# Rotary projection: queries and keys by even and odd places, half as many products, the sum of the two terms on VectorE

## The edit

Queries and keys are projected once, with weights `wp` in which the even places of all 16 heads stand in the first 128 columns and the odd places in the other 128 (ScalarE copies them so). Rotation then swaps the two halves of the result: the sine product of half c reads half 1 - c of the same PSUM tile, and the sign sits in the first half of the sine table. Queries and keys have a PSUM tile each, `ps_q[0]` and `ps_q[1]`. VectorE writes the cosine products into `F`, the sine products into `turned`, and adds them itself; GpSimd's addition is gone. Cosine and sine are loaded by even and odd rows, the sine in this stage and not ahead of it. The parts are stored by one transfer for each half in place of one for both, so there are twice as many.

```diff
--- before.py
+++ after.py
@@ -1371,9 +1371,17 @@
 
 def rotary_weights(raw):
 
+
     w2 = raw.w2[:, :, :].rearrange("p m d -> p (m d)")
-    return [(raw.w1[:, :, 0:3 * D], raw.a["qkv_wT"].rearrange("(c p) n -> p c n", p=P)),
-            (w2[:, 0:T], raw.a["cos"]), (w2[:, T:2 * T], raw.a["sin"])]
+    return [(raw.w1[:, :, 0:3 * D], raw.a["qkv_wT"].rearrange("(c p) n -> p c n", p=P))] + [
+        (w2[half * 64:(half + 1) * 64, odd * T:(odd + 1) * T], by_place(raw.a["cos"], odd))
+        for odd in range(2) for half in range(2)]
+
+
+def by_place(table, odd):
+
+
+    return table.rearrange("(n two) t -> two n t", two=2)[odd]
 
 
 class Rounded:
@@ -1727,7 +1735,7 @@
     def scalar_first(self, act, g):
         s = g % 2
         if g >= 2:
-            act.wait_ge(self.written[s], 16 * 2 * PARTS * (g // 2))
+            act.wait_ge(self.written[s], 16 * 4 * PARTS * (g // 2))
             act.wait_ge(self.glob, START + PARTS * g)
         for which in range(2):
             act.wait_ge(self.f_ok, START + 2 * g + which + 1)
@@ -1763,39 +1771,47 @@
 
     def sync(self, sp, g):
         s, b, h = g % 2, g // 2, g % 2
-        rows = lambda t, n: t[b * D:(b + 1) * D, n, h * GT:(h + 1) * GT].rearrange("(c p) t -> p c t", p=P)
+
+        def out(t, n, lo, tile, w):
+            rows = t[b * D:(b + 1) * D, n, lo:lo + w].rearrange("(h c i) t -> c h i t", c=DC, i=HD // 2)
+            for c in range(DC):
+                sp.dma_start(rows[c], tile[:, c, 0:w]).then_inc(self.written[s], 16)
         for n, done in enumerate((self.first, self.second, self.third)):
             sp.wait_ge(done, START + 2 * g + 1)
-            sp.dma_start(rows(self.qparts, n), self.q[n][s][:, :, :]).then_inc(self.written[s], 16)
+            out(self.qparts, n, h * GT, self.q[n][s], GT)
         for n in range(PARTS):
             sp.wait_ge(self.glob, START + PARTS * g + n + 1)
-            w = G * KBLK + h * NGL
-            to = self.kparts[b * D:(b + 1) * D, n, h * G * KBLK:h * G * KBLK + w].rearrange("(c p) t -> p c t", p=P)
-            sp.dma_start(to, self.k[n][s][:, :, 0:w]).then_inc(self.written[s], 16)
+            out(self.kparts, n, h * G * KBLK, self.k[n][s], G * KBLK + h * NGL)
 
     def all_written(self, sp):
         for s in range(2):
-            sp.wait_ge(self.written[s], 16 * 2 * PARTS * (NG // 2))
+            sp.wait_ge(self.written[s], 16 * 4 * PARTS * (NG // 2))
 
 
 def project_rotary(nc, ph, X, ident, raw, qparts, kparts, V):
 
     hT = ph.sb("hT", [P, 2, DC, GT])
-    (w, _), (cos, _), (sin, _) = rotary_weights(raw)
-    wr = ph.sb("wr", [P, DC, 2 * D])
-    AB = ph.sb("AB", [P, 2, 2, DC, GT])
+    w = raw.w1[:, :, 0:3 * D]
+    loaded = 16 * len(rotary_weights(raw))
+    cos = raw.w2[:, :, :].rearrange("p m d -> p (m d)").rearrange("p (c t) -> p c t", c=DC)
+    sin = ph.sb("sin", [P, DC, T])
+    wp = ph.sb("wp", [P, DC, 2, DC, P])
+    turned = ph.sb("turned", [P, 2, DC, GT])
     ps_t = ph.ps("ps_t", [P, DC, GT])
-    ps_q, ps_r = ph.ps("ps_q", [P, DC, GT]), ph.ps("ps_r", [P, DC, GT])
+    ps_q = [ph.ps(f"ps_{n}", [P, DC, GT]) for n in "qk"]
     ps_v = ph.ps("ps_v", [P, 2, D])
     ln = LayerNorm(ph, X, ident, hT, ps_t)
     split = SplitBlocks(ph, qparts, kparts)
-    consts, r_mm, ab_ok = ph.sem("consts"), ph.sem("r_mm"), ph.sem("ab_ok")
+    sin_in = ph.dma_sem("sin_in")
+    wp_ok, sin_ok, q_mm, ab_ok = ph.sem("wp_ok"), ph.sem("sin_ok"), ph.sem("q_mm"), ph.sem("ab_ok")
     v_mm, v_ok = ph.sem("v_mm"), ph.sem("v_ok")
 
     with nc.Block() as block:
         @block.sync
         def _(sp):
             ph.start(sp)
+            load_once(sp, sin_in, [(sin[half * 64:(half + 1) * 64, odd, :], by_place(raw.a["sin"], odd))
+                                   for odd in range(2) for half in range(2)])
             for g in range(NG):
                 split.sync(sp, g)
             split.all_written(sp)
@@ -1808,15 +1824,8 @@
             ln.pool(pool, 0)
             ln.pool(pool, 1)
             for g in range(NG):
-                h = g % 2
                 if g < NG - 2:
                     ln.pool(pool, g + 2)
-                for s in range(2):
-                    if g >= 2 and s == 0:
-                        pool.wait_ge(split.rest, START + 2 * (g - 1))
-                    pool.wait_ge(ab_ok, START + (2 * g + s + 1) * DC)
-                    nc.gpsimd.tensor_tensor(split.F[h][:, s, :, :], AB[:, s, 0, :, :], AB[:, s, 1, :, :],
-                                            ALU.add).then_inc(split.f_ok, 1)
                 if g:
                     split.pool(pool, g - 1)
             split.pool(pool, NG - 1)
@@ -1824,32 +1833,50 @@
         @block.vector
         def _(dve):
             ln.vector(dve, 0)
-            dve.wait_ge(raw.next_in, 16 * 3)
-            pair = lambda t: t[:, :, 0:2 * D].rearrange("p c (n two) -> p c n two", two=2)
-            nc.vector.tensor_scalar(pair(wr)[:, :, :, 0], pair(w)[:, :, :, 1], -1.0, None, ALU.mult).then_inc(consts, 1)
-            nc.vector.tensor_copy(pair(wr)[:, :, :, 1], pair(w)[:, :, :, 0]).then_inc(consts, 1)
             ln.vector(dve, 1)
+            dve.wait_ge(raw.next_in, loaded)
+            dve.wait_ge(sin_ok, START + 1)
+
+            def products(g, s):
+
+                h, u = g % 2, 2 * g + s
+                now = slice(h * GT, (h + 1) * GT)
+                dve.wait_ge(q_mm, START + u + 1)
+                dve.wait_ge(split.rest, START + 2 * (g - 1))
+                dve.wait_ge(split.f_ok, START + u - 1)
+                for c in range(DC):
+                    nc.vector.tensor_tensor(split.F[h][:, s, c, :], ps_q[s][:, c, :], cos[:, c, now], ALU.mult)
+                for c in range(DC):
+                    i = nc.vector.tensor_tensor(turned[:, s, c, :], ps_q[s][:, 1 - c, :], sin[:, c, now], ALU.mult)
+                i.then_inc(ab_ok, 1)
+
+            def total(g, s):
+                dve.wait_ge(ab_ok, START + 2 * g + s + 1)
+                F = split.F[g % 2][:, s, :, :]
+                nc.vector.tensor_tensor(F, F, turned[:, s, :, :], ALU.add).then_inc(split.f_ok, 1)
             for g in range(NG):
-                h = g % 2
-                now = lambda t: t[:, h * GT:(h + 1) * GT]
                 if g < NG - 2:
                     ln.vector_moments(dve, g + 2)
-                for s in range(2):
-                    dve.wait_ge(split.f_ok, START + 2 * g + s - 1)
-                    for c in range(DC):
-                        dve.wait_ge(r_mm, START + (2 * g + s) * DC + c + 1)
-                        nc.vector.tensor_tensor(AB[:, s, 0, c, :], ps_q[:, c, :], now(cos), ALU.mult)
-                        nc.vector.tensor_tensor(AB[:, s, 1, c, :], ps_r[:, c, :], now(sin), ALU.mult
-                                                ).then_inc(ab_ok, 1)
-                    if s == 0 and g:
-                        split.vector(dve, g - 1)
+                products(g, 0)
+                if g:
+                    split.vector(dve, g - 1)
+                total(g, 0)
+                products(g, 1)
                 if g < NG - 2:
                     ln.vector_rows(dve, g + 2)
+                total(g, 1)
             split.vector(dve, NG - 1)
 
         @block.scalar
         def _(act):
+            act.wait_ge(raw.next_in, loaded)
+            for odd in range(2):
+                nc.scalar.copy(wp[:, :, :, odd, :],
+                               w[:, :, 0:2 * D].rearrange("p c (s n two) -> p c s n two", s=2, two=2)[:, :, :, :, odd]
+                               ).then_inc(wp_ok, 1)
             ln.scalar(act, 0, 0)
+            act.wait_ge(sin_in, 64)
+            nc.scalar.mul(sin[:, 0, :], sin[:, 0, :], -1.0).then_inc(sin_ok, 1)
             for g in range(NG):
                 b, h = g // 2, g % 2
                 if g < NG - 1:
@@ -1866,22 +1893,19 @@
 
         @block.tensor
         def _(pe):
-            keep_dense(nc, ident, ps_r[:, 0, :], 5)
+            keep_dense(nc, ident, ps_q[1][:, 0, :], 5)
             ln.tensor(pe, 0)
-            pe.wait_ge(raw.next_in, 16 * 3)
-            pe.wait_ge(consts, START + 2)
+            pe.wait_ge(wp_ok, START + 2)
             for g in range(NG):
                 h = g % 2
                 pe.wait_ge(ln.hTok, START + (g + 1) * DC)
                 for s in range(2):
+                    pe.wait_ge(ab_ok, START + 2 * (g - 1) + s + 1)
                     for c in range(DC):
-
-                        pe.wait_ge(ab_ok, START + (2 * g + s - 1) * DC + c + 1)
-                        for out, weight in ((ps_q, w), (ps_r, wr)):
-                            for k in range(DC):
-                                i = nc.tensor.matmul(out[:, c, :], weight[:, k, s * D + c * P:s * D + (c + 1) * P],
-                                                     hT[:, h, k, :], start=(k == 0), stop=(k == DC - 1))
-                        i.then_inc(r_mm, 1)
+                        for k in range(DC):
+                            i = nc.tensor.matmul(ps_q[s][:, c, :], wp[:, k, s, c, :], hT[:, h, k, :],
```

(2 more changed lines are left out.)

## The computation

```python
def rotate_half(x):
    x1 = x[..., ::2]
    x2 = x[..., 1::2]
    return jnp.stack((-x2, x1), axis=-1).reshape(x.shape)

def rope_cos_sin(seq_len, dtype=jnp.float32):
    inv_freq = 1.0 / ROPE_BASE ** (jnp.arange(0, HEAD_DIM, 2, dtype=jnp.float32) / HEAD_DIM)
    pos = jnp.arange(seq_len, dtype=jnp.float32)
    freqs = jnp.outer(pos, inv_freq)
    emb = jnp.concatenate([freqs, freqs], -1)
    return (jnp.cos(emb)[None, None].astype(dtype), jnp.sin(emb)[None, None].astype(dtype))
...
qkv = x @ qkv_w.T
qkv = qkv.reshape(B, S, 3, HEADS, HEAD_DIM)
qkv = jnp.transpose(qkv, (2, 0, 3, 1, 4))
q, k, v = (qkv[0], qkv[1], qkv[2])
cos, sin = rope_cos_sin(S, x.dtype)
q = q * cos + rotate_half(q) * sin
k = k * cos + rotate_half(k) * sin
mask = block_mask(S)
scores = jnp.einsum('bhqd,bhkd->bhqk', q, k) * scale
```

## The kernel as it stood

| | before |
|---|---|
| median of 3 executions | 3219.25 us (3217.22 to 3224.27) |
| profiled execution | 3232.8 us, span 3231.0 us |
| busy over the span | PE 87%, DVE 60%, ACT 48%, POOL 31% |
| 2305 to 2325 us, in the middle of the walk | PE busy 19.25 of 20 us, DVE 18.94, ACT 7.01, POOL 12.57; granted clock 1.00 |
| 2365 to 2385 us, near the end of the walk | PE busy 19.25 of 20 us, DVE 10.41, ACT 5.41, POOL 10.62; granted clock 1.00 |
| waits in the stage, largest first | POOL for DVE's products 59.1 us; ACT for PE's value products 42.5 us; DVE for PE's rotated products 28.5 us |

### Its profile

How to read it: one execution, slowest core, us unless ns; L and a number is a source line. 1 busy time by engine, 2 the same in 40 slices (tenths; PEclk the granted TensorE clock), 3 DMA queues, 4 the chain that set the end, 5 groups by cost and what they waited for, 6 DMA issues and landing times. The chain is left out here.

```text
span 3231.0 us, 47958 instructions
## 1 busy us (share of the span) xinstructions
PE 2816.2 (87%) x15738; PEld 1704.0 (53%) x15785; DVE 1946.9 (60%) x4265; ACT 1535.6 (48%) x2917; POOL 1005.1 (31%) x1402
## 2 busy tenths in 40 slices
PE   8699999999995399997884599996968998988879
PEld 3244444444443298985552489894534554534444
DVE  7668788888827744443657644444956663527852
ACT  4257777777751245453111254542324665245544
POOL 4322222222201145452101244543564443110112
PEclk9679999999997699998996799998988999998889
DMA  8622222222123144433003244423233442200001
GB/s 296 219 60 63 80 66 73 72 65 80 53 73 131 46 92 87 96 71 67 0 0 131 61 84 98 88 50 91 80 105 96 108 108 70 65 1 1 0 7 46
DMA packets 183894, 248.74 MB, mean 77 GB/s; under 512 B 40040, under 2 KB 128872, under 8 KB 183680
## 3 DMA queue, kind: packets, MB, share of 16 engines
q1 hardware_dynamic: 151904, 211.07, 21.8%
q0 software_dynamic: 30720, 33.98, 6.6%
q10 hardware_dynamic: 1056, 1.02, 0.1%
HBM read 153.44 MB, written 90.92 MB: 76 GB/s over the span
## 5 line engine op out<-in xcount | busy, mean ns | idle before, releaser
L2030 DVE CUSTOM_DVE_ANT_0 s0Ah_SD<-s0Ah_ps_s,s0Ah_table 128x1024 f32<-128x1024 f32 x512 | 607.2, 1222 | 157.7 <-PE s0Ah_ps_s L2088 157.7
L2054 ACT ACTIVATE s0Ah_PM<-s0Ah_ps_x 128x512 f32<-128x512 f32 x1024 | 531.1, 601 | 193.4 <-PE s0Ah_ps_x L2113 101.8
L2088 PE MATMUL s0Ah_ps_s<-s0Ah_plus_k,s0Ah_plus_q 48*128 48x512 f32 x1024 | 425.9, 480 | 25.5 <-DMA s0Ah_plus_k<-s0A_parts 21.6
L2010 POOL TENSOR_TENSOR s0Ah_DG<-s0Ah_SD,s0Ah_mx 128x128 f32<-128x128 f32 x512 | 205.0, 400 | 555.1 <-DVE s0Ah_mx L2030 555.1
L2088 PEld LDWEIGHTS s0Ah_ps_s<-s0Ah_plus_k,s0Ah_plus_q 48*128 48x128 f32 x1024 | 168.6, 195 | 276.0 <-DVE s0Ah_mx L2030 178.5
L2133 PE MATMUL s0Ah_ps_v<-s0Ah_PM,s0A_V 128*17 128x512 f32 x2048 | 274.5, 608 | 0.0
L2113 PE MATMUL s0Ah_ps_x<-s0Ah_plus_q,s0Ah_plus_k 50*128 50x512 f32 (+3 forms) x640 | 238.8, 390 | 0.0
L2308 DVE CUSTOM_DVE_ANT_0 s4Ch_SD<-s4Ch_ps_s,s4Ch_table 128x264 f32<-128x264 f32 x448 | 168.2, 429 | 92.2 <-PE s4Ch_ps_s L2389 89.7
L2113 PE MATMUL s0Ah_ps_x<-s0Ah_minus_q,s0Ah_minus_k 50*128 50x512 f32 (+3 forms) x640 | 221.0, 393 | 0.0
L2337 ACT ACTIVATE s4Ch_PM<-s4Ch_ps_x 128x512 f32<-128x512 f32 (+1 forms) x256 | 131.2, 564 | 123.0 <-PE s4Ch_ps_x L2416 122.9
L2122 PE MATMUL s0Ah_ps_x<-top_ident,s0Ah_DG 128*128 128x128 f32 x512 | 169.9, 332 | 0.0
(11 more groups left out here) (453 smaller groups left out, 6718.0 us busy)
## 6 DMA issues: line engine op xcount, KB each, us to landing
s1W_raw_w<-in_L_ffn_w SPq DMA_DIRECT2D x16, 1024.0 KB
s3W_raw_w<-in_L_ffn_w SPq DMA_DIRECT2D x16, 1024.0 KB
s0A_parts<-s0Ap_sp_top SPq DMA_DIRECT2D x24, 512.0 KB
s0A_parts<-s0Ap_sp_rest SPq DMA_DIRECT2D x24, 512.0 KB
s0Ah_plus_q<-s0A_parts SPq DMA_DIRECT2D x64, 128.0 KB, 2.7
s0Ah_plus_k<-s0A_parts SPq DMA_DIRECT2D x64, 128.0 KB, 3.1
s0Ah_minus_q<-s0A_parts SPq DMA_DIRECT2D x64, 112.0 KB, 2.6
s0Ah_minus_k<-s0A_parts SPq DMA_DIRECT2D x64, 112.0 KB, 2.8
```

The source lines that it names most:

```text
L2010: nc.gpsimd.tensor_tensor(DG[p % 3][:, r * TB + t, :], SD[i % NSD][:, t * P:(t + 1) * P], mx[p % 3][:, r * TB + t:r * TB + t + 1].to_broad ...
L2030: nc.vector.tensor_tensor_reduce(SD[i % NSD][:, :], ps_s[i % 2][:, :, :].rearrange("p a n -> p (a n)"), table[:, (TB - 1 - t) * P:(TB - 1 ...
L2054: nc.scalar.activation(PM[n % NPB][:, :], ps_x[u % NX][:, :], ACT.Exp).then_inc(e_ok, 1)
L2088: x = nc.tensor.matmul(ps_s[i % 2][:, half, :], q[at(r), t * P:(t + 1) * P], k[at(r), half * GT:(half + 1) * GT], start=True, stop=True)
```

## Forecast, written ahead of the run

TensorE's bound passes to VectorE at 16 us a group: six groups lose 18 us, the last two 12, the end about 1, together 31, less 2 for ragged start and half clock; 3190 us, 3174 to 3206 8 times in 10.

## Measured

The edit saved 1.5% of the run time.

The changed kernel takes 3175.55 us (median; 3169.47 to 3183.8) against 3221.76 us beside it. The ratio is 0.9846, with a 95% interval of 0.9829 to 0.9863: 50 us less than 3219.25 us by the ratio, and from 44 to 55 us. The forecast had 29 us less.

The account below looks back on a forecast made before the run.

Parts of the forecast that it names:

- TensorE as the bound before, losing some 7 us a group: Projection stage: TensorE, busy 19.25 of 20 us, loses the rotated products, about 7 us a group, leaving some 12 us.
- VectorE as the bound after: Projection stage: VectorE becomes the bound, keeping eight products a group and gaining two additions, 2.4 us more.
- GpSimd's additions slow VectorE's rows and subtractions: Projection stage: GpSimd's additions, 5.5 us a group, slow VectorE; four normalized rows took 7.04 us, one alone can take 401 ns.
- VectorE's undisturbed list of about 13 us a group: Projection stage: VectorE's work for one group, undisturbed by GpSimd, takes about 13 us.
- GpSimd's remaining two subtractions put 2 to 4 us a group back: Groups with normalization: GpSimd's two subtractions, 2.17 us each, add 2 to 4 us to VectorE's list, giving 16 us.
- The sum: Whole stage: six groups lose 18 us, the last two 12, the end about 1; 31 us, less 2.
- The last two groups and the end, 12 + 1 = 13 us less: Stage's end: last two groups lose 6 us each; after the last products a 1.2 us addition replaces GpSimd's 2.8.
- 2 us taken off for a ragged start and for half clock: Projection stage: 2 us deducted from the 31 us gain for a ragged start and stretches at half clock.
- The way to a slower kernel, TensorE at 1.2 GHz for most of the stage: Projection stage: TensorE, idle a quarter of the time, drops to 1.2 GHz; 24 us a group, kernel about 3255 us.

## Review

### Why the prediction was wrong: right bound, disturbance of VectorE taken too large

The main cause of the outcome: two things had to happen together, and they did. TensorE bounded the projection stage at 19.1 us a group of 512 tokens, and projecting queries and keys once took 7 us off it (12.2 us between transposes where TensorE sets the pace); and VectorE, which was busy in 18.94 of 20 us, could follow only because GpSimd's additions of the two rotary products, which had held it up, were gone. Measured on the stage's length in the traces: halved projection, with all of the change but the move of the additions, 19.4 us less (172.7 to 153.3), additions on VectorE alone 3.6 us less (172.7 to 169.1), both 48.4 us less (172.7 to 124.3). So 25 us of the 48 belong to neither part by itself. Over the whole kernel the ratios say the same: 0.9925, 0.9991 and 0.9846. What the separate PSUM tiles for queries and keys and the doubled stores do by themselves wasn't tried; both are in the 19.4 us.

Point by point:

- TensorE as the bound before, losing some 7 us a group: right. With only the additions moved, VectorE's busy time fell to 12.75 of 20 us, and a group still took 19.1 us.
- VectorE as the bound after: right. It is busy in 19.93 of 20 us, and TensorE waits for it by way of ScalarE in two of six groups.
- GpSimd's additions slow VectorE's rows and subtractions: right. With them back on GpSimd, a group took 16.8 us, a row 1351 ns in the mean and a keys' subtraction 2837 ns; without, 13.3 us, 641 and 1217 ns.
- VectorE's undisturbed list of about 13 us a group: somewhat too long. In the changed kernel a group in the middle of the walk took VectorE 13.87 us, of which 1.5 us is what the four rows lose (2.89 us in place of 1.37); no other instruction of VectorE in such a group is longer than its undisturbed time. That leaves 12.35 us.
- GpSimd's remaining two subtractions put 2 to 4 us a group back, 3 in the sum, so 16 us a group: **this is the step that failed**, a term of the right kind and twice the measured size. It measured 1.5 us a group, so 12.35 + 1.52 = 13.87 us and not 13 + 3 = 16. In the kernel before almost every microsecond of GpSimd's work had fallen beside VectorE's work in SBUF. In the changed kernel GpSimd's first subtraction starts just behind VectorE's addition and itself waits about 1 us (3.11 us in place of 2.13); then it runs beside the products that read PSUM, which keep their 0.66 to 0.69 us. Only the second meets the rows. Moving the rows ahead of the additions and the keys' products, so that both GpSimd subtractions fall beside them, with nothing else changed, raised VectorE's list to 16.1 us a group, 3.8 us above the undisturbed one, and the stage by 11.3 us. So the estimate of 2 to 4 us fits that order and not the order of the changed kernel, whose lists hadn't been laid side by side.
- The sum: six groups with normalization were to lose 18 us. From VectorE's first product of the first group to that of the seventh they lost 34.5 us (114.3 to 79.9), so these groups hold 16 of the some 20 us by which the forecast fell short. The mean of 13.3 us is under 13.87, because the first group has no subtractions before it and the sixth is followed by no moments (12.2 and 12.1 us).
- The last two groups and the end, 12 + 1 = 13 us less: right as a sum, 13.4 us were measured (52.3 to 38.9, from the seventh group's first product to the first load of the attention stage). But the addition at the end didn't get shorter at all: it took 2.34 us on GpSimd before and 2.73 us on VectorE after, and not 1.2, since it met GpSimd's second subtraction. The two groups made up for it, so that the sum came out near was in part luck.
- 2 us taken off for a ragged start and for half clock: not found. The way to VectorE's first product was 0.6 us shorter, and VectorE's list took 13.87 us with and without a slip of the granted clock.
- The way to a slower kernel, TensorE at 1.2 GHz for most of the stage: it didn't come. The granted clock stayed at 0.91 or more from 2245 to 2345 us, in stretches of 20 us where TensorE was busy between 13.8 and 19.25 of 20 us.

The Trainium skill has the rule behind this, in SBUF — State Buffer, section "SBUF: two separate sides": VectorE and GpSimd share one pair of ports as an exclusive lock, held for a whole instruction, which a VectorE instruction needs if it runs in a two-port mode, or if it has two inputs in SBUF while GpSimd's instruction reads SBUF. The traces agree: the additions and subtractions with both operands in SBUF, and the normalized rows, are the ones that grow (1.22 to 3.38 us, 0.4 to 2.4 us), and those with one operand in PSUM stay at 656 to 694 ns in every kernel here. By that rule the disturbance is to be counted by instruction and by neighbour in the order, not by GpSimd's busy time. The order of the rows alone, with the same work on GpSimd, made 2.3 us a group, as the rule has it.

### What to carry to other kernels

When a change moves the bound from one engine to the next, price that next engine without what the change takes out of its way: its busy time before can hold long waits inside its instructions, which show as a median of 1311 ns for an instruction whose minimum is 401. Lay the new order of VectorE's and GpSimd's lists side by side, and count only the GpSimd instructions that fall beside VectorE's work in SBUF (here the additions, the subtractions and the rows); put VectorE's instructions that read PSUM beside GpSimd's work. Take a group's length from the starts of two like instructions, as their records overlap: four rows of 0.40 us one behind the other take 1.37 us. And look at such a pair of edits together: alone they gave 19 and 4 us of the stage, both gave 48.

### What the runs showed of the hardware

- The record of an instruction that is held off counts the waiting as busy time, on both engines. A GpSimd subtraction of 2.13 us is recorded with 3.11 us when it starts 0.11 us behind a VectorE addition; VectorE's subtraction of 1.22 us is recorded with 3.38 us behind GpSimd's addition.
- The two engines take turns by instructions, so short instructions pay most. Four rows took 1.37 us with GpSimd idle, 2.89 us when the first met a GpSimd instruction under way, 5.01 us beside two GpSimd instructions and 7.02 us beside three, of 2.2 to 2.4 us. With the additions on GpSimd the first of four rows took 0.40 us, the others 2.43, 2.2 and 2.2 us. The moments, which VectorE computes from SBUF too, stayed at 0.40 to 0.43 us in every kernel, but no long GpSimd instruction fell beside them, so these runs don't show whether they can be held off.
- Twice as many transfers of half the size cost little. For the last parts of the keys the queue of SyncE issues six transfers in 3.76 us in place of three in 1.41 us, and from VectorE's last subtraction to the first load of the attention stage it takes 13.2 us in place of 12.4 (2346.12 to 2359.31 us; 2396.87 to 2409.31 us). So some 0.8 us is hidden in the 10.0 us by which the last stretch got shorter. A kernel that differs in the stores alone wasn't tried.
